# Selective-scan layer on eight cores: lead cells written by ScalarE, carry clip in two parts, second chunk transposed on TensorE

### What does this kernel compute?

```python
xn = layernorm(x)                                  # x: 16 x 2048 x 1024
x_in, res = split(xn @ in_proj_w.T + b); x_in = silu(x_in)
dlt_raw, Bm, Cm = split(x_in @ x_proj_w.T + b)     # 16, 1024, 1024
delta = clip(softplus(dlt_raw @ dt_proj_w.T + b), 1e-5, 0.1)
A = clip(-exp(A_log), -5, -0.01)                   # 1024 x 16
for each time step:                                # state h: 1024 x 16
    h = clip(h * clip(exp(A * dt), 1e-6, 1) + (B * dt * x)[..., None], -100, 100)
    y = sum(h, axis=-1) * C + D_param * x
out = x + (y * silu(res)) @ out_proj_w.T + b + ffn(xn)   # ffn: one 1024 x 1024 linear map
```

### Which lines change?

Three things are altered. The lead cells of slot s are written by ScalarE, in two parts of 8 states: the first just ahead of the exponentials of group 1 (group 0 for slot 0), the second ahead of those of group 3. The carry clip on VectorE becomes two: state group 0 between scans 1 and 2 of its slot, groups 1 to 3 after scan 0 of the next; VectorE's wait for its own last scan at the slot's end goes. The second chunk is transposed by 32 TensorE transposes into four PSUM banks, and copied out by VectorE (two tiles, after scan 0 of slot 0) and ScalarE (two tiles, in slot 0); SyncE's first four DMA transposes go, and its load of `g2` comes in slot 1. Beside this, ScalarE's `ln_rstd(1)` comes after all eight `silu_x(0, m)` and not after the fourth, the dummy exponential into `scr` goes, and VectorE's `ln_apply(1, t)` comes after `u` of slot 0.

```diff
@@ sync
-            for t in range(NTT):
-                transpose(1, t)
-            sy.wait_ge(d_t[1], 64)
-            for i in range(2):
-                sy.dma_start(out=ft(g2[i], 0, D)[0:64, :], in_=g2_d.ap()[:, i * D:(i + 1) * D]).then_inc(d_g, 16)
...
+                if s == 1:
+                    sy.wait_ge(pe_T, 2 * NTT)
+                    for i in range(2):
+                        sy.dma_start(out=ft(g2[i], 0, D)[0:64, :],
+                                     in_=g2_d.ap()[:, i * D:(i + 1) * D]).then_inc(d_g, 16)
@@ tensor
+                if g == 0 and s == 0:
+                    te.wait_ge(v_xT, 3)
+                if g == 0 and s == 1:
+                    te.wait_ge(act_xT, 4)
...
+            def transpose(c, t):
+                if c == 0 and t >= 2:
+                    te.wait_ge(act_ap, t - 1)
+                else:
+                    te.wait_ge(v_ap, t + 1 + 2 * c)
+                for k in range(DCH):
+                    mm = te.transpose(xT_ps[c][t][:, k * 128:(k + 1) * 128],
+                                      xn01[t][:, k * 128:(k + 1) * 128], eye[:, :])
+                mm.then_inc(pe_T, 1)
...
+                if s == -1:
+                    te.wait_ge(act_x, DCH)
+                    for t in range(NTT):
+                        transpose(1, t)
@@ vector
-            ln_nmr(1)
-            v.wait_ge(v_nmr, 2)
-            v.wait_ge(pe_T, NTT)
-            for t in range(NTT):
-                ln_apply(1, t)
-
-            def lead(s):
...
+            def clip_carry(s, g0, g1):
+
+                k = s % DCH
+                v.wait_ge(v_scan, s * NG + g1)
+                v.tensor_scalar(carry[:, k * NST + g0 * GRP:k * NST + g1 * GRP],
+                                bass.AP(h, g0 * GW + SEG - 1, [[NST * SEG, 128], [SEG, (g1 - g0) * GRP]]),
+                                100.0, -100.0, op0=ALU.min, op1=ALU.max).then_inc(v_clo if g0 == 0 else v_chi, 1)
...
                 if 0 <= s < NSL:
                     scan(s, 0)
+                if 0 <= s - 1 and keeps(s - 1):
+                    clip_carry(s - 1, 1, NG)
+                if s == 0:
+                    evac_xT(1, 0)
+                    evac_xT(1, 1)
...
+                if s == -1:
+                    ln_nmr(1)
+                    v.wait_ge(v_nmr, 2)
+                    v.wait_ge(pe_T, NTT)
+                    for t in range(NTT):
+                        ln_apply(1, t)
...
                     scan(s, 1)
...
+                    if keeps(s):
+                        clip_carry(s, 0, 1)
                     scan(s, 2)
                     scan(s, 3)
-                if 0 <= s < NSL:
-                    v.wait_ge(v_scan, (s + 1) * NG)
-                if w < NSL:
-                    lead(w)
-                if 0 <= s < NSL and s // DCH % NCHB != NCHB - 1:
...
@@ scalar
+            def lead(s, n0):
+
+                c, k = divmod(s, DCH)
+                if c % NCHB:
+                    sc.wait_ge(v_clo, kept(s - DCH))
+                    sc.wait_ge(v_chi, kept(s - DCH))
+                src = carry[:, k * NST + n0:k * NST + n0 + 8] if c % NCHB else zero16[:, n0:n0 + 8]
+                sc.activation(bass.AP(da, n0 * SEG + 1, [[NST * SEG, 128], [SEG, 8]]), src,
+                              AF.Identity).then_inc(act_ld, 1)
...
             def da_exp(s, g):
...
+                if g == (1 if s else 0):
+                    lead(s, 0)
+                if g == 3:
+                    lead(s, 8)
...
             for m in range(DCH):
                 silu_x(0, m)
-                if m == 3:
-                    ln_rstd(1)
-            sc.activation(scr[:, :], eps_c[:, :], AF.Exp)
+            ln_rstd(1)
...
+                if s == 0:
+                    evac_xT(1, 2)
+                    evac_xT(1, 3)
```

More of the change, by code:

```diff
@@ L135, in build_core @@
         mv = [sb(f"mv{i}", [128, 2 * NTT], F32) for i in range(2)]
-        scr = sb("scr", [128, 1], F32)
         pS = [pst("pS0"), pst("pS1")]
@@ L177, in build_core @@
         v_cl, v_t1, v_u = sem("v_cl"), sem("v_t1"), sem("v_u")
-        v_car, v_lead = sem("v_car"), sem("v_lead")
+        v_clo, v_chi, act_ld = sem("v_clo"), sem("v_chi"), sem("act_ld")
         v_msq, v_var, v_nmr = sem("v_msq"), sem("v_var"), sem("v_nmr")
@@ L230, in bank @@
             return pX if bank_of[key] == "X" else pO
-        xT_ps = [p[:, :].bitcast(F16) for p in (pB, pC, pR, pS[0])]
+        xT_ps = [[p[:, :].bitcast(F16) for p in (pB, pC, pR, pS[0])],
+                 [p[:, :].bitcast(F16) for p in (pS[0], pX, pO, pS[1])]]
         y_bank = [pX, pDT, pB, pO, pC, pR, pS[0], pS[1]]
@@ L240, in build_core, with keeps, kept @@
         x_idx = {(kind, c, t): q for q, (kind, c, t, _) in enumerate(x_uses)}
+        def keeps(s):
+            return s // DCH % NCHB != NCHB - 1
+        def kept(s):
+            return sum(keeps(q) for q in range(s + 1))
         blk = es.enter_context(nc.Block())
@@ L260, in transpose @@
             def transpose(c, t):
[L261 to L264, removed]
+                sy.wait_ge(act_ap, (c - 2) * NTT + t + 3)
                 if c == 3 and t == 0:
@@ L270, in transpose @@
                     out=bass.AP(xnT[c % 4], t * 128, [[DCH * TC, 128], [TC, DCH], [1, 128]]),
-                    in_=xn01[t] if c == 1 else xn[:, :]).then_inc(d_t[c % 2], 16)
-            for t in range(NTT):
-                transpose(1, t)
-            sy.wait_ge(d_t[1], 64)
-            for i in range(2):
-                sy.dma_start(out=ft(g2[i], 0, D)[0:64, :], in_=g2_d.ap()[:, i * D:(i + 1) * D]).then_inc(d_g, 16)
+                    in_=xn[:, :]).then_inc(d_t[c % 2], 16)
             for s in range(0, NSL):
@@ L411, in x_in @@
                     te.wait_ge(v_win, m + 1)
-                    te.wait_ge(v_xT, 2)
-                    te.wait_ge(act_xT, 2)
+                if c < 2:
+                    te.wait_ge(v_xT, 2 * (c + 1))
+                    te.wait_ge(act_xT, 2 * (c + 1))
                 else:
-                    te.wait_ge(d_t[c % 2], 64 * ((c + 1) // 2))
+                    te.wait_ge(d_t[c % 2], 64 * (c // 2))
                 wait_bank(("x", c, m))
@@ L540, in last_mm @@
                     mm.then_inc(pe_y, 1)
+            def transpose(c, t):
[7 more added lines that the diff above has]
+                mm.then_inc(pe_T, 1)
             te.wait_ge(v_eye, 1)
             for t in range(NTT):
[L544 to L551, removed]
+                transpose(0, t)
             for m in range(DCH):
@@ L655, in _, with evac_xT @@
             cast_win(0)
+            def evac_xT(c, t):
+                v.wait_ge(pe_T, c * NTT + t + 1)
+                v.tensor_copy(bass.AP(xnT[c], t * 128, [[DCH * TC, 128], [TC, DCH], [1, 128]]),
+                              xT_ps[c][t].rearrange("p (k j) -> p k j", j=128)).then_inc(v_xT, 1)
             for t in range(2):
-                v.wait_ge(pe_T, t + 1)
-                v.tensor_copy(bass.AP(xnT[0], t * 128, [[DCH * TC, 128], [TC, DCH], [1, 128]]),
-                              xT_ps[t].rearrange("p (k j) -> p k j", j=128)).then_inc(v_xT, 1)
+                evac_xT(0, t)
             for m in range(1, 8):
@@ L691, in scan @@
                         v.wait_ge(v_u, s + 1)
-                    v.wait_ge(v_lead, s + 1)
+                if g % 2 == 0:
+                    v.wait_ge(act_ld, 2 * s + g // 2 + 1)
                 if s >= 1:
                     v.wait_ge(pe_s, (s - 1) * NG + g + 1)
-                    if g == 0 and (s - 1) // DCH % NCHB != NCHB - 1:
-                        v.wait_ge(v_car, car_n[s - 1])
+                    if g == 0 and keeps(s - 1):
+                        v.wait_ge(v_clo, kept(s - 1))
+                    if g == 1 and keeps(s - 1):
+                        v.wait_ge(v_chi, kept(s - 1))
                 v.tensor_tensor_scan(h[:, g * GW:(g + 1) * GW], da[:, g * GW:(g + 1) * GW], u[p][:, :],
                                      0.0, op0=ALU.mult, op1=ALU.add).then_inc(v_scan, 1)
-            car_n = {}
             for s in range(-1, NSL + 1):
@@ L796, in _, with evac_xT @@
                 apply(0, t, x01[0][t], xn01[t])
+            def evac_xT(c, t):
+                sc.wait_ge(pe_T, c * NTT + t + 1)
+                sc.activation(bass.AP(xnT[c], t * 128, [[DCH * TC, 128], [TC, DCH], [1, 128]]),
+                              xT_ps[c][t].rearrange("p (k j) -> p k j", j=128), AF.Identity).then_inc(act_xT, 1)
             for t in range(2, NTT):
-                sc.wait_ge(pe_T, t + 1)
-                sc.activation(bass.AP(xnT[0], t * 128, [[DCH * TC, 128], [TC, DCH], [1, 128]]),
-                              xT_ps[t].rearrange("p (k j) -> p k j", j=128), AF.Identity).then_inc(act_xT, 1)
+                evac_xT(0, t)
             def silu_x(c, m):
@@ L838, in da_exp @@
                     sc.wait_ge(v_ac, 2)
+                    sc.wait_ge(v_ini, 7)
+                if g == (1 if s else 0):
+                    lead(s, 0)
+                if g == 3:
+                    lead(s, 8)
```

(2 more changed lines are left out.)

### Where does the old version spend its time?

How to read it: one execution, slowest core, us unless ns; L and a number is a source line. 1 busy time by engine, 2 the same in 40 slices (tenths; PEclk the granted TensorE clock), 3 DMA queues, 4 the chain that set the end, 5 groups by cost and what they waited for, 6 DMA issues and landing times.

```text
span 1418.8 us, 16181 instructions; the slowest of 8 cores (1413.7 to 1418.8 us)
## 1 busy us (share of the span) xinstructions
PE 1085.8 (77%) x4320; PEld 433.0 (31%) x4320; DVE 1342.3 (95%) x834; ACT 1177.9 (83%) x1770; POOL 126.6 (9%) x198
## 2 busy tenths in 40 slices
PE   4637767779768887778886887688878797987876
PEld 2213323223323333323332332233323233332322
DVE  5578999999999999999999999999999999999996
ACT  2759999998869998899888989699986979788781
POOL 1200000000110100110010011101000000111100
PEclk9868887898989898999999999899988989999888
DMA  9992134447693555534673465723364337464422
GB/s 268 186 136 74 43 81 125 99 91 119 93 135 62 83 109 123 115 68 103 112 95 102 112 101 110 132 74 79 100 112 70 72 70 142 72 140 82 84 49 65
DMA packets 98615, 144.98 MB, mean 102 GB/s; under 512 B 35344, under 2 KB 59472, under 8 KB 98528
## 3 DMA queue, kind: packets, MB, share of 16 engines
q0 software_dynamic: 28544, 79.44, 31.3%
q1 hardware_dynamic: 69984, 64.50, 20.3%
HBM read 101.45 MB, written 35.65 MB: 97 GB/s over the span
## 4 chain that ended last, share of the span: by engine, by line
DVE 48%; issue 15%; PE 15%; ACT 11%; DMA 7%; SPq 2%; DVEq 1%; ACTq 0%
DVE h L697 44%; ACT da L840 6%; PE pS L480 3%; DMA xnT<-wo 3%; PE pB L451 3%; DMA xnT<-xn 3%; PE pC L461 2%; DVE y L710 2%; DMA yb<-x 1%; SPq L269 1%; PE pX L419 1%; ACT L840 1%; PE pX L491 1%; PE pO L491 1%; PE pX L494 1%
## 5 line engine op out<-in xcount | busy, mean ns | idle before, releaser
L697 DVE TENSOR_TENSOR_SCAN h<-da,u 128x2056 f16<-128x2056 f16 x256 | 1122.9, 4426 | 30.4 <-DMA u<-u 14.4
L840 ACT ACTIVATE da<-dl,consb 128x512 f16<-128x512 f16 x1024 | 646.6, 712 | 1.9 <-DVE h L697 0.6
L480 PE MATMUL pS<-h,eye 128*128 128x512 f16 x1024 | 299.6, 423 | 231.8 <-DVE h L697 231.0
L480 PEld LDWEIGHTS pS<-h,eye 128*128 128x128 f16 x1024 | 96.0, 103 | 400.5 <-issue 326.0
L451 PE MATMUL pB<-xin,wx 128*128 128x512 f16 x512 | 159.5, 468 | 0.8 <-ACT Bf L863 0.8
L461 PE MATMUL pC<-xin,wx 128*128 128x512 f16 x512 | 126.2, 391 | 0.0
L471 PE MATMUL pR<-xnT,win 128*128 128x512 f16 x512 | 120.9, 379 | 0.0
L355 POOL DMA_DIRECT2D yt<-ost x56 | 49.2, 883 | 803.3 <-ACT ost L900 749.0
L419 PE MATMUL pX<-xnT,win 128*128 128x512 f16 x208 | 62.3, 453 | 59.0 <-DMA xnT<-xn 33.0
L807 ACT ACT_TABLE_LOAD x42 | 53.9, 1283 | 57.9 <-PE pX L419 52.5
L840 ACT ACT_TABLE_LOAD x63 | 80.8, 1283 | 6.8 <-DVE h L697 5.9
(11 more groups left out here) (137 smaller groups left out, 990.1 us busy)
## 6 DMA issues: line engine op xcount, KB each, us to landing
wo<-wos POOLq DMA_DIRECT2D x56, 512.0 KB, 8.8
xt<-x POOLq DMA_DIRECT2D x48, 512.0 KB, 9.4
u<-u SPq DMA_DIRECT2D x62, 384.0 KB, 3.3
yt<-xt SPq DMA_DIRECT2D x60, 256.0 KB, 5.7
yt<-ost POOLq DMA_DIRECT2D x56, 256.0 KB, 6.7
wx<-w_x POOLq DMA_DIRECT2D x15, 256.0 KB, 20.7
xnT<-x SPq DMA_DIRECT2D x4, 512.0 KB, 7.8
da<-w_in SPq DMA_DIRECT2D x4, 512.0 KB, 12.1
```

The costliest lines, as they stand in the source:

```text
L480: mm = te.matmul(pS[s % 2][:, :], eye[:, :], h[:, n * SEG + 2:(n + 1) * SEG], start=(n == 0), stop=(n == NST - 1))
L697: v.tensor_tensor_scan(h[:, g * GW:(g + 1) * GW], da[:, g * GW:(g + 1) * GW], u[p][:, :], 0.0, op0=ALU.mult, op1=ALU.add).then_inc(v_scan, 1)
L840: sc.activation(da[:, n * SEG + 2:(n + 1) * SEG], dl[s % 2][:, :], AF.Exp, scale=cc(C_AL + k * NST + n)).then_inc(act_da, 1)
```

### How long did it take before?

| what | value |
|---|---|
| time, median of three | 1423.2 us |
| profiled execution, its time / span of its slowest core | 1420.5 / 1418.8 us |
| spans of the cores; granted clock | 1413.7 to 1418.8 us; 0.877 to 0.886 |
| busy DVE (VectorE) | 1342.3 us, 95% |
| busy ACT (ScalarE) | 1177.9 us, 83% |
| busy PE (TensorE matmul) | 1085.8 us, 77% |
| scans on DVE (L697), 256 | 1122.9 us, 4426 ns each; 30.4 us idle before them, 14.4 of it after the DMA u<-u |
| lead cells on DVE (L682 and L680), 48 + 16 | 209 and 202 ns each |
| carry clip on DVE (L754), 48 | 169 ns each |
| exponentials on ACT (L840), 1024 | 712 ns each |
| matmuls of `x_in` (L419) into pX on PE, 208 | 59.0 us idle before them, 33.0 of it after the DMA xnT<-xn |

### What happened to the run time?

Run time went down by 3.2%.

The changed kernel takes 1377.51 us (median of four, 1374.66 to 1381.22) against 1423.43 us before: the ratio is 0.9676, with a 95% interval of 0.9648 to 0.9704. That is 45.9 us less. The profiled execution took 1381.22 us and its slowest core, core 2, spans 1379.5 us; the eight cores span 1367.3 to 1379.5 us, where before they lay about 5 us apart (1413.7 to 1418.8).

The account below looks back on a forecast made before the run. VectorE was taken to bound the kernel nearly everywhere. Savings of 25 (slots), 14 (wait before slot 2) and 7 (first scan), less 1 (PSUM copies) and 6 (late lead cells), made 39 us: 1384 us, range 1370 to 1402.

Parts of the forecast that it names:

- the mechanism: VectorE at each slot's end: lead write, clip and wait for the last scan cost 0.57 us a slot.
- the estimate of a clip: VectorE: each of the two replacing clips lasts 0.17 us, about 0.1 overlapping a neighbour, so costs 0.08 us.
- the saving of a slot: VectorE at the slot's end: 0.4 us saved in each of 62 slots, 25 us.
- the first scan: Start: last silu near 38.5 instead of 48.3 us; first scan 9 earlier, less some 2 for normalization: 7 us.
- the wait before slot 2: Start: 13.8 us wait for the copy of u, queued behind second-chunk transposes on SyncE, vanishes with them; 14 us.
- the late lead cells: ScalarE, one slot boundary in each chunk: lead cells late by about a microsecond in six slots, 6 us back.
- 25 + 14 + 7 - 1 - 6: Whole kernel: slots 25, slot 2's wait 14, first scan 7, less PSUM copies on VectorE (1.3) and late lead cells 6.

### Why the time fell, and where the prediction was right and wrong

**The main cause.** VectorE bounds the kernel. At the end of each of 64 slots it stood for the scan it had just issued, to write the lead cells and to clip the carries. With no instruction left that waits for a scan just issued, a slot steps by 20.21 us instead of 20.72 where there are clips, and by 20.07 instead of 20.65 where there are none. Over 59 of the slots, counted from the fifth of VectorE's products of pS and Cf (one a slot) to the last, this makes 32.0 us by the median core (1225.4 to 1193.4), of 47.9 us in the span. With the end of a slot changed and the start left as it was, the kernel took 0.9813 of the time before; with the start changed and the end of a slot left as it was, 0.9915. When the second part of the clip was put one place earlier in the changed kernel, so that it waited for the scan just issued, with the same work, the step with clips was 20.73 us again and the kernel took 0.9858 of the time before, against 0.9676. VectorE's work is the small part: the lead writes put back on VectorE, in places where they wait for no scan just issued, cost 0.14 us a slot.

**Right: the mechanism and the estimate of a clip.** The prediction was that VectorE loses time at each slot's end to the lead write, the clip and the wait for the last scan. It read 0.57 us for them from one slot, and 0.08 us for each clip that replaces it; a clip costs 0.06 us from start to start.

**Too small: the saving of a slot.** It said 0.4 us in 62 slots, 25 us. The slot it was read from is one of a last chunk, which has no clip: 20.65 us. The others took 20.72. And it took off two clips everywhere, though the 16 slots of last chunks have none after either. Measured are 0.51 and 0.58 us; 48 x 0.51 + 16 x 0.58 = 33.8 us.

**Right: the first scan.** It was to come 7 us earlier, since ScalarE finishes its silus before it turns to the second chunk's statistics. By the median core it starts at 48.7 instead of 56.1 us, 7.4 earlier. Both terms held: the last silu ends 9.7 us earlier (37.7 instead of 47.4) where 9.8 were forecast, and 2.3 us of that are lost to VectorE's normalization, which now ends just ahead of the scan, where 2 were forecast. With the statistics put back after the fourth silu the first scan starts at 57.0.

**Too large: the wait before slot 2.** The prediction let the wait of 13.8 us go whole, because the copy of `u` stood in SyncE's queue behind the DMA transposes. It did: on core 5 it was issued at 105.27 us, once the last of them had landed at 103.4, and took 5.9 us. It no longer stands there; it is issued at 76.86 us, but then it lands after 21.4 us, because the loads of weights and of `w_out` keep the DMA engines full (a busy share of 0.9 or more on every core until 104 us). VectorE stands 3.4 to 8.7 us before slot 2, and on three cores 3.9 to 7.5 us before slot 3 (there for ScalarE, which on core 2 had stood 11.9 us for a late load of `x`). With the copy of `w_out` issued some 60 us later the second wait is gone as well as the first, and the fifth product comes 9.1 us earlier. The step that failed was "these go, and the wait with them": removing what stood ahead in the queue did not remove the traffic. It also explains why the statistics put back after the fourth silu cost 8.3 us at the first scan but only 2.9 us at VectorE's fifth product: the copy of `u` is issued later, but into engines that are sooner free (the copy of `w_out` lands at 98 to 99 us there, instead of 107 to 112).

**Right in kind, wrong in place: the late lead cells.** Six us were set aside, because the lead cells, now behind the silus on ScalarE, would be late by a microsecond at one slot boundary in each of six chunks. In the changed kernel three cores of eight lost 1.9 to 5.8 us at one such boundary, one lost 1.0 at another, four lost nothing there. ScalarE on core 5, which lost nothing, then on core 0 with its VectorE (timelines):

```profile
565.18 0.24 ACT L861 ACTIVATE da<-carry 128x8 f16<-128x8 f16 x1
```

```profile
567.63 1.28 ACT L830 ACT_TABLE_LOAD   x1 [7.91 <-PE pX L424]
...
570.08 0.24 ACT L861 ACTIVATE da<-carry 128x8 f16<-128x8 f16 x1
```

```profile
570.49 4.44 DVE L715 TENSOR_TENSOR_SCAN h<-da,u 128x2056 f16<-128x2056 f16 x1 [5.76 <-ACT da L861]
```

And TensorE of core 0:

```profile
564.17 3.27 PE L424 MATMUL pX<-xnT,win 128*128 128x512 f16 x8 [10.35 <-DMA xnT<-xn]
```

The chain is read upward: TensorE stands 10.35 us for a DMA transpose, ScalarE 7.91 us for TensorE ahead of the silu, the lead cells behind the silu are late, and so is the scan. On core 5 the transpose was 5.9 us less late (its wait was 4.44 us), and the lead cells came in time. So the mechanism is there, but it strikes where a transpose lands late, not at each chunk. On core 2, the slowest, VectorE stood 8.4 us at 414 us behind TensorE, which had waited 12.65 us for a transpose there. Such waits widen the spread of the cores. How much the lead cells can cost shows with the end of a slot changed and the start left as it was: there TensorE stood 6.5 to 11.8 us for a transpose at 894 to 906 us on every core, and seven cores lost 2.6 to 6.1 us on VectorE. The kernel before has that wait of TensorE too (7.5 to 11.1 us, at 918 to 922 us on every core), but with the lead cells on VectorE only two cores lost 1.7 and 5.8 us there. In the changed kernel TensorE has no wait of over 4 us at that place; why the new start removes it is not shown.

**The sum.** 25 + 14 + 7 - 1 - 6 was 39 us. Measured by the median core, the start gave 12.5 us where 14 + 7 - 1 = 20 were forecast (14.0 up to the fifth product, less 1.5 for three shorter slots), and the slots with all their waits 33.5 where 25 - 6 = 19 were. The forecast of 1384 us came within 6.5 us of the measured 1377.5 in part by luck: the start was put 7.5 us too high, and the slots 14.5 us too low. What remains, 1.9 us, lies in the last slot and the tail and in the difference between median values; I did not take it apart.

### What carries over to other kernels?

Where one engine is the bound, look from start to start at each small instruction that waits for the instruction just issued on the same engine, and at the one behind it: there the idle time stands in pieces of 0.1 to 0.2 us, of which the list of waits shows only a part (in the kernel before 11.1 us ahead of scans, for `carry` and `da` written by VectorE, where 32 were to be had). Put another instruction between the two before thinking of moving work away. When a small write moves to another engine, look at what that engine waits for just ahead of it: a late transfer there now reaches the engine that is the bound. When a transfer is late because of its place in a queue, look at how full the DMA engines are before counting its whole wait as gained.

### What did the hardware show that was not expected?

A short instruction that is held delays not only itself. When the second part of the clip was put where it waited for the scan just issued, it started 0.20 us late, and the scan behind it started 0.38 us after it instead of 0.06, though every result that this scan waits for had long been there (its part of the clip stood two scans back). Together 0.20 + 0.32 = 0.52 us. A likely reason, argued and not tested, is that the scan's own waits are taken up only once the held clip has been issued, and a clip of 0.17 us is too short to hide them, while a scan of 4.4 us hides them. The kernel before agrees with it: there the lead write is the held instruction, 0.2 us late, and the clip behind it, which has no wait of its own, starts 0.08 us after it, while a scan in that place starts 0.38 us after it (though that scan waits for the lead write too).

The Trainium skill, "VectorE: DVE Perf Modes", section "The DRAIN you can't avoid", says of a test with eight copies in a row that a semaphore after each costs nothing extra. In its section "Rules for kernel authors" the same page of the Trainium skill asks for fewer instructions and not fewer semaphores. Here, with short instructions behind a scan of 4.4 us, the trace differs: with equal instructions, one wait on the scan just issued costs 0.51 us a slot, while two more instructions that wait for nothing just issued cost 0.14 us together.

A copy of 384 KB within SBUF, issued from SyncE's queue, took 21.4 us to land on core 5 while the loads of GpSimd's queue kept the DMA engines full (16.1 to 21.4 us over the cores), and 3.1 us by the median of that core. The Trainium skill, "DMA: Bandwidth & Descriptors", section "Queues, rings and completion order", says that each DMA engine goes round the queues that have work for it, a packet at a time; the trace agrees in so far as both queues moved data on core 5 from 76.9 to 98.2 us, 1.85 MB for GpSimd's and 0.72 MB for SyncE's, but no run here separates this from other forms of sharing.
